# GNN, linear attention and a 30-step FFN on one core: three sums for a next-round tile move from GpSimd to VectorE, the variance goes behind the step's sum

### Which function is being tuned?

```python
xn = layernorm(x)
gnn = relu(segment_sum((xn @ Wg)[src] * w[:, None], dst))
mix = attention(xn)      # no softmax: K, V layer-normed per head of 64, kv = K^T V / N, Q kv, @ Wo^T + bo
x = x + gnn + mix
h = layernorm(x)
for _ in range(30):
    h = h + 0.01 * tanh(h)
    h = h * sigmoid(h)
    h = layernorm(h) * ln_w + ln_b
    h = h @ W.T + b
out = x + h
```

### What was edited?

GpSimd's three additions and ScalarE's three copies go. VectorE makes the three sums straight from PSUM, in the same steps as GpSimd's additions had, right behind `v_low` (and `hot`). ScalarE's copy of the transposed tile, `xb_copy`, moves to the next step and stands ahead of the normalisations instead of behind them. The variance of a step, until now at once behind its statistics, is issued at the end of the step, behind the sum of the next tanh. TensorE's waits on the removed semaphores become waits on `x_summed`, `g_done` and `messages_copied`. Three SBUF buffers go.

```diff
@@ GpSimd
-            def x_sum(i, e):
-                pool.wait_ge(S("x_sum_stored"), i * 16)
-                pool.wait_ge(S("x_normed"), i)
-                pool.wait_ge(S("g_done"), i + EARLY_X + 1)
-                pool.wait_ge(S("attention_copied"), i + 1)
-                pool.tensor_tensor(x_1[0:R], x_r[0:R], g_out[e][0:R], ALU.add).then_inc(S("x_summed"), 1)
-            def g_add_uncovered(j):
...
-            def g_add_x(j, e):
...
-                    if xx and s == B_TAIL:
-                        g_add_uncovered(t * 2 + (EARLY_G - 1))
...
@@ ScalarE
-            def x_copy(i, use):
...
-            def g_sums(j):
...
-            def g_relu(j, use):
...
                     if not (last and s + 1 >= SLOTS):
                         copy_t(n + 1, (h + s + 1) % 2, n)
+                    if xx and s == X_AT[0] + 1:
+                        xb_copy(xb_use(t, 0), True)
+                    if xx and s == B_TAIL + 2:
+                        xb_copy(xb_use(t, 1), False)
+                    if xx and s == X_AT[1] + 1:
+                        xb_copy(xb_use(t, 2), True)
+                    if g and s == A_TAIL + 2:
+                        xb_copy(xb_use(t, 3), False)
                     if not (last and s + 2 >= SLOTS):
                         norm(n + 2, (s + 2) % QUADS, BY_ACT[xx])
-                    if xx and s == X_AT[0]:
-                        xb_copy(xb_use(t, 0), True)
...
@@ VectorE
+            def x_sum(i, e, use):
+                dve.wait_ge(S("x_sum_stored"), i * 16)
+                dve.wait_ge(S("x_normed"), i)
+                dve.wait_ge(S("g_done"), i + EARLY_X + 1)
+                dve.wait_ge(S("xb_multiplied"), use + 1)
+                v.tensor_tensor(x_1[0:R], XB[0:R, 0:D], g_out[e][0:R], ALU.add).then_inc(S("x_summed"), 1)
...
                 quad_stats(q, lane(T, q, unit_tiles(n)), unit_tiles(n), "stats")
+
+            def f_var(n, q):
                 if n < LAST_ROUND:
                     quad_var(q, unit_tiles(n), "stats", n + 1, "variance")
...
+                    if xx and s == B_TAIL:
+                        g_copy(t * 2 + (EARLY_G - 1))
+                    if g and s == A_TAIL:
+                        g_copy(t * 2 + EARLY_G)
+                    if xx and s == B_TAIL + 3:
+                        g_read(t * 2 + (EARLY_G - 1), xb_use(t, 1), g_x[0:R], g_out[1][0:R])
+                    if g and s == A_TAIL + 3:
+                        g_read(t * 2 + EARLY_G, xb_use(t, 3), g_x[0:R], g_out[0][0:R])
...
+                            if s == X_AT[e] + 2:
+                                x_sum(t * 2 + e, e, xb_use(t, 2 * e))
...
                         f_sum(n + QUADS, q, product(b, unit_tiles(n)))
+                    if not (last and s + 4 >= SLOTS):
+                        f_var(n + 4, (s + 4) % QUADS)
@@ TensorE
-                if g == 0 and j > EARLY_G - 1:
-                    pe.wait_ge(S("sums_copied"), j - (EARLY_G - 1))
-                elif g == 0 and j >= 2:
+                if g == 0 and j >= 2:
                     pe.wait_ge(S("messages_copied"), messages_free(j))
```

More of the change, by code:

```diff
@@ L315, in build @@
         g_agg = sb("g_agg", [128, D])
-        g_c = sb("g_c", [128, D])
-        g_r = sb("g_r", [128, D])
-        x_r = sb("x_r", [128, D])
         g_out = [sb(f"g_out{e}", [128, D]) for e in range(2)]
@@ L631, in gather_uncovered @@
                                             compute_op=ALU.add).then_inc(S("u_added"), 16)
-            def x_sum(i, e):
-                pool.wait_ge(S("x_sum_stored"), i * 16)
-                pool.wait_ge(S("x_normed"), i)
-                pool.wait_ge(S("g_done"), i + EARLY_X + 1)
-                pool.wait_ge(S("attention_copied"), i + 1)
-                pool.tensor_tensor(x_1[0:R], x_r[0:R], g_out[e][0:R], ALU.add).then_inc(S("x_summed"), 1)
-            def g_add_uncovered(j):
-                pool.wait_ge(S("g_uncovered_loaded"), j * 16 + 16)
-                pool.wait_ge(S("sums_copied"), j - (EARLY_G - 2))
-                pool.tensor_tensor(g_agg[0:R], g_c[0:R], g_u[0:R], ALU.add).then_inc(S("messages_copied"), 1)
-            def g_add_x(j, e):
[L647 to L650, removed]
             def x_rstd(i):
@@ L698, in f_trip @@
                             gather(t * 2 + (EARLY_G + 1), i, second_tile[-1] if i == second_tile[0] else None)
-                    if xx and s == B_TAIL:
-                        g_add_uncovered(t * 2 + (EARLY_G - 1))
[L701 to L706, removed]
                     for e in range(2):
-                        if xx and s == X_AT[e] + 2:
-                            x_sum(t * 2 + e, e)
                         if xx and s == X_AT[e] + 4:
@@ L769, in xb_copy @@
                 nc.scalar.activation(xb_t[:].rearrange("p b r -> p (b r)"), XB[:, 0:2 * R], ACT.Copy, bias=1.0 if raised else 0.0).then_inc(S("xb_copied"), 1)
-            def x_copy(i, use):
-                act.wait_ge(S("x_summed"), i)
-                act.wait_ge(S("xb_multiplied"), use + 1)
-                nc.scalar.activation(x_r[0:R], XB[0:R, 0:D], ACT.Copy).then_inc(S("attention_copied"), 1)
-            def g_sums(j):
-                act.wait_ge(S("messages_copied"), j)
-                act.wait_ge(S("bursts_multiplied"), bursts_before(j + 1, 0))
-                nc.scalar.activation(g_c[0:R], messages(j), ACT.Copy).then_inc(S("sums_copied"), 1)
-            def g_relu(j, use):
-                act.wait_ge(S("g_done"), j)
-                act.wait_ge(S("xb_multiplied"), use + 1)
-                nc.scalar.activation(g_r[0:R], XB[0:R, 0:D], ACT.Relu).then_inc(S("relu_done"), 1)
             def early_norm(q):
@@ L936, in f_trip @@
                         tanh(n + QUADS, s % QUADS, (h + s) % 2)
[L937 to L944, removed]
             trips_of_f(act, f_trip)
@@ L1339, in _ @@
                         f_stats(n, n)
+                        f_var(n, n)
                 for n in range(3):
@@ L1605, in f_trip @@
                         if s == B_TAIL + 1:
-                            g_transpose(t * 2 + (EARLY_G - 1), "attention_copied", t * 2 + 1)
+                            g_transpose(t * 2 + (EARLY_G - 1), "x_summed", t * 2 + 1)
                         if s == X_AT[1]:
-                            x_transpose(t * 2 + 1, "relu_done", t * 2 + 1)
+                            x_transpose(t * 2 + 1, "g_done", t * 2 + EARLY_G)
                         for k in bursts_at(s + SLOTS)[1]:
@@ L1614, in f_trip @@
                         if s == A_TAIL + 1:
-                            g_transpose(t * 2 + EARLY_G, "attention_copied", t * 2 + 2)
+                            g_transpose(t * 2 + EARLY_G, "x_summed", t * 2 + 2)
                         first_tile, second_tile = bursts_at(s)
```

### What does the profiler show before the change?

The page is one execution under the profiler, slowest core; times in us unless marked ns, Lnnn a source line. Parts: engine busy times, 40 slices in busy tenths (PEclk is TensorE's granted clock), DMA queues, the critical chain, the costliest instruction groups (busy, mean ns, idle before and its releaser), DMA issues.

```text
span 4140.8 us, 82979 instructions
## 1 busy us (share of the span) xinstructions
PE 3677.6 (89%) x30416; PEld 3264.0 (79%) x30416; DVE 3526.9 (85%) x5836; ACT 3421.4 (83%) x5133; POOL 3236.4 (78%) x3829
## 2 busy tenths in 40 slices
PE   0788868989888999999899999999999999999999
PEld 0566557777777888888888888888888888899999
DVE  6777668888888888888988888888888888999998
ACT  3333268888888898998898989988989899999998
POOL 4677788888888888888888888888888886555555
PEclk9999889999999999999999999999999999999999
DMA  8555422222223222222322222223222222100000
GB/s 290 165 158 151 111 83 77 80 78 79 79 78 96 80 81 76 79 82 76 103 81 79 76 81 79 77 79 106 74 79 82 76 78 55 53 1 1 1 1 26
DMA packets 215586, 340.33 MB, mean 82 GB/s; under 512 B 79353, under 2 KB 152695, under 8 KB 215187
## 3 DMA queue, kind: packets, MB, share of 16 engines
q0 software_dynamic: 80960, 219.99, 18.7%
q1 hardware_dynamic: 120126, 83.28, 7.0%
q10 hardware_dynamic: 14100, 31.75, 2.3%
HBM read 298.20 MB, written 36.65 MB: 81 GB/s over the span
## 4 chain that ended last, share of the span: by engine, by line
PE 40%; DVE 30%; ACT 12%; POOL 10%; issue 6%; DMA 1%; ACTq 0%; DVEq 0%; POOLq 0%; SPq 0%
PE MM L1515 21%; PE TR L1507 10%; DVE st L1241 8%; DVE v_low L1281 7%; DVE T L1266 5%; POOL gat_even L614 5%; ACT T L812 4%; PE AGG L1421 4%; ACT T L817 3%; ACT v_high L826 3%; PE MM L1467 2%; POOL rs L582 2%; DVE hot L1149 2%; DVE ve L1246 2%; DVE hot L1146 2%
## 5 line engine op out<-in xcount | busy, mean ns | idle before, releaser
L614 POOL DMA_INDIRECT gat_even<-xn_d,src_cur x1496 | 1511.1, 1010 | 397.5 <-issue 366.9
L1515 PE MATMUL MM<-w_high,v_high 128*128 128x256 f32 x5880 | 1734.1, 295 | 0.0
L1515 PE MATMUL MM<-w_low,v_high 128*128 128x256 f32 x5880 | 1667.6, 284 | 0.0
L1515 PE MATMUL MM<-w_high,v_low 128*128 128x256 f32 x5880 | 1665.7, 283 | 0.0
L1241 DVE BATCH_NORM_STATS2 st<-T 128x6 f32<-128x512 f32 x1470 | 971.6, 702 | 266.4 <-ACT T L812 256.4
L1515 PEld LDWEIGHTS MM<-w_high,v_high 128*128 128x128 f32 x5880 | 1134.6, 193 | 0.0
L1515 PEld LDWEIGHTS MM<-w_low,v_high 128*128 128x128 f32 x5880 | 1133.0, 193 | 0.0
L1515 PEld LDWEIGHTS MM<-w_high,v_low 128*128 128x128 f32 x5880 | 1131.1, 192 | 0.0
L817 ACT ACTIVATE T<-T,sh,rs 128x256 f32<-128x256 f32 x2072 | 1096.2, 596 | 26.6 <-DVE sh L1251 26.6
L1507 PE MATMUL TR<-ident,T 128*128 128x128 f32 x5916 | 832.3, 285 | 272.7 <-DVE v_low L1281 238.2
L1507 PEld LDWEIGHTS TR<-ident,T 128*128 128x128 f32 x5916 | 659.7, 144 | 478.5 <-DVE v_low L1281 375.5
(11 more groups left out here) (206 smaller groups left out, 2694.4 us busy)
## 6 DMA issues: line engine op xcount, KB each, us to landing
gat_even<-xn_d,src_cur POOLq DMA_INDIRECT x1496
a_x<-in_x SPq DMA_DIRECT2D x24, 512.0 KB, 7.7
xn_d<-a_x ACTq DMA_DIRECT2D x24, 512.0 KB, 4.1
out_rows<-x_cur SPq DMA_DIRECT2D x23, 512.0 KB
a_x<-xn_d ACTq DMA_DIRECT2D x20, 512.0 KB, 3.8
x_n<-xn_d SPq DMA_DIRECT2D x80, 128.0 KB
x_d<-x SPq DMA_DIRECT2D x80, 128.0 KB
x_cur<-x_d SPq DMA_DIRECT2D x20, 512.0 KB, 4.0
```

Of the source, the lines that this page charges most:

```text
L614: pool.indirect_dma_start(gat[gathered_in(j)][c][:], None, xn_d, bass.IndirectOffsetOnAxis(ap=src_cur[j % 2][:, c:c + 1], axis=0)).then_in ...
L1515: last = mm(MM[b][0:R, t // 2, t % 2 * D:(t % 2 + 1) * D], rows_, w, start=k == 0, stop=k == len(products) - 1)
```

### How long did it take before?

| | |
|---|---|
| time, median of 3 runs | 4140.76 us (4136.35 to 4142.34) |
| profiled execution | 4142.62 us, its span 4140.8 us |
| busy: PE / DVE / ACT / POOL | 3677.6 / 3526.9 / 3421.4 / 3236.4 us |
| share of the span | 89% / 85% / 83% / 78% |
| chain that ended last | PE 40%, DVE 30%, ACT 12%, POOL 10%, issue 6% |
| mean granted TensorE clock | 0.971 |
| first pass and opening | to about 570 us |
| rounds with side work (40 trips) | 570 to 3554 us |
| last round (10 trips) | from 3554 us |

### Did it help?

Faster: a run takes 2.4% less time than it did.

| | us, median | ratio to before, 95% interval |
|---|---|---|
| before | 4139.4 (4136.4 to 4142.3) | 1 |
| changed | 4040.0 (4039.0 to 4041.4) | 0.976 [0.974, 0.978] |

Faster by 99 us (2.4%), where 120 were forecast (4021 us, range 3960 to 4095).

A forecast was written before the change was run, and what follows sets the result against it. GpSimd was taken to bound the first round, three TensorE idles to lengthen rounds 2 to 4. Savings of 2.8 us over 29 trips (81) and 3.9 over ten (39) made 120: 4021 us, range 3960 to 4095.

The forecast's parts named there:

- part 1: On GpSimd, six additions go from each trip of rounds 2 to 4, taking 4.3 us off its own work.
- part 2: On ScalarE, six copies go from each trip of rounds 2 to 4, saving 1.7 us.
- part 3: On ScalarE, copying the transposed tile one step later removes four waits for TensorE's XB transposes, 2.5 us a trip.
- part 4: On VectorE, six sums from PSUM add 2.0 us a trip (1.7 to 2.5), none in a hot step.
- part 5: On VectorE, the variance behind the sum awaits nothing: plain step 3.80 becomes 3.70 us, saving 1.5 us a trip.
- rival C: Slower: the late variance delays GpSimd's power and VectorE stands at the shift; 4207 us, chance 10%.
- part 6: On VectorE, variances no longer stall behind GpSimd's additions: 1.5 us off a trip, between none and 2.1.
- third idle: TensorE's longest stand in a trip of rounds 2 to 4, at VectorE's 6.98 us step: 0.7 off 2.68 us.
- the slow clock: TensorE's clock falling after its longest idle, 1.5 us a trip; forecast to stay, as idle near 2 us remains.
- rival A: The floor: the third idle shrinks enough that TensorE's clock stays up, saving 1.5 us more; 3971 us, chance 20%.
- Rival B: Half: VectorE's six sums take what the stalls give, only the first round and one idle improve; 4082 us, 20%.
- rival D: Nothing: the time taken off ScalarE and GpSimd was idle elsewhere, hot alone sets the trip; 4141 us, 6%.

The follow-up runs named there:

- e7: The changed kernel with six spare additions a trip on GpSimd, in the steps of the removed ones, read by nobody; 4144.0 us.
- e4: The kernel before with the transposed tile's copy one step later and the late variance, the sums still on GpSimd; 4144.7 us.
- e8: The changed kernel with six spare small copies a trip on ScalarE, in the places of the removed copies; 4042.5 us.
- e2: The changed kernel with ScalarE's copy of the transposed tile back in its old step, behind the normalisations; 4069.6 us.
- e6: The kernel before with only the copy of the transposed tile moved one step later, ahead of the normalisations; 4102.7 us.
- e3: The kernel before with only the three sums moved to VectorE, copy and variance in their old places; 4053.9 us.
- e1: The changed kernel with the variance back in its old place, ahead of the sum; 4004.6 us.
- e5: The changed kernel with the variance early only in the two steps ahead of a hot pair, late elsewhere; 4036.8 us.
- e11: The changed kernel with the variance early, the hot pair split over two steps and the second pair moved earlier; 3959.4 us.

### Why was the prediction right, and where it was wrong?

The direction and the size were right (120 forecast, 99 measured), and the two largest parts, GpSimd's relief and the copy, are confirmed. But one part had the wrong sign, and a saving that the sum left out hid some of that. That these two errors nearly cancelled in rounds 2 to 4 is luck.

1. *GpSimd's additions (part 1).* Right, and more than it was given: e7 and e4 show that this relief is the sums' gain. In rounds 2 to 4, where I called GpSimd "close behind the bound but not on it", it matters as well: with the load back these trips are at 75.3 us (e7) against 72.8.
2. *ScalarE's copies (part 2).* 1.7 us of busy time, correct and without effect (e8).
3. *The copy one step later (part 3).* Right: the wait went whole, and e2, e4, e6 and the step from e3 to e1 price it at 28 to 50 us.
4. *Six sums on VectorE (part 4).* 0.41 us each, forecast 0.42. That they cost the trip nothing follows from e7 and e4: with GpSimd's load equal, the kernels with and without them take the same time (4144.0 and 4144.7).
5. *The variance behind the sum (part 5).* **This is the step that failed.** I credited VectorE with 0.1 us a step; the measured effect is a loss of 16 to 39 us. The pitch on VectorE did shorten, from the second statistics to the next `v_low` 1.94 us before and 1.80 in a median step. But the variance is ready 1.20 us behind the statistics instead of 0.20, and VectorE waits for the power that follows it. I had this as rival C, with its place, and set its price at nothing in rounds 2 to 4 and 0.4 us a trip in the first. Its sign that I named, over 3 us of waiting at the shift in rounds 2 to 4, is there (3.2 us as the mean of the 29 trips). So by one of the two signs that I gave for it the forecast was wrong in these rounds, though its time came. The late variance did not outweigh the rest, so C as a whole did not come.
6. *VectorE's stalls (part 6).* 1.5 us a trip forecast. With the variance early (e1) its 15 rows take 3.3 us instead of 4.7: 1.4. It stalls on beside gathers: in e1 62 of 193 variances that began beside a running gather took over 0.25 us.

In the Trainium skill, VectorE: DVE Perf Modes, section "The DRAIN you can't avoid", the paragraph that the prediction takes against the edit also says that a next instruction that is not held starts earlier. So the overlap in the earlier trace rows doesn't have to disagree with that section, contrary to what I wrote. Going by the row was right, as the shorter pitch (1.80 against 1.94 us) shows.

*The sum.* For the first round I gave 68.2 us a trip; e1 has a mean of 68.15 over eight trips, the changed kernel 70.02. The missing 1.9 x 10 us are the late variance, for which I had left 0.4 a trip, and nearly all of the 21 us between forecast and result. For rounds 2 to 4 the third idle was to shrink from 2.68 to some 2.0 and is 2.31, and I let the slow clock stay. It stayed only in 15 of the 29 trips (before: in all 29). The windows view of the same 32 transposes and matmuls in two trips of the changed kernel, the counterpart of the earlier trace rows:

```profile
2268.55:2272.31 3.76, 3.76 (x32) 3.76 (x33) 3.76 (x7) 3.31 (x6) 2.99 (x4) 1.00 0.40 104
2485.63:2490.92 5.29, 5.29 (x33) 5.29 (x33) 4.21 (x8) 4.19 (x6) 4.53 (x5) 0.68 0.36 99
```

14 x 1.5 = 21 us, an estimate, were thus gained that I had left out. The late variance cost as much in these rounds: e1's 29 trips have a mean of 72.08 us, 0.74 less or 21 us in all, and the clock fell in 3 of them instead of 15. So rival A came by half, rival C's mechanism in part, and the two nearly cancelled there. Rival B's reason (VectorE pays for its sums) is refuted by e3, e4 and e7, rival D by the result.

### What carries over to other kernels?

When engines pass a unit round in a fixed order, ask of each small instruction who is waiting for its result, not how long it takes where it stands: a 0.17 us instruction moved behind a 1.2 us one saved its own engine 0.14 us a step, delayed its result by 1.0 us, and cost 35 us in all. An engine that waits 2 us in a 75 us trip is not free: taking some 4.3 us off it gave 2.5 us a trip in rounds 2 to 4, and putting the load back took them again. If one long step in fifteen sets the longest idle of the bottleneck, spreading it (45 us here, for an edit of a few lines) can be worth more than trimming the average. And an experiment has to be checked in its own trace for having removed what it was to remove: e5 had not.

### What did the runs show of the hardware?

- The length of one idle alone doesn't decide whether the clock falls. Counted over the 29 trips of rounds 2 to 4 by the longest idle before a transpose: 2.68 us, a fall in all 29 (before); 2.31 us, in 15 (changed); 2.52 us, in 13 (e3), yet 2.49 us, in 3 (e1); 0.72 us, in none (e11). What else decides is open.
- A `hot` instruction of VectorE (two inputs from SBUF) that has begun holds GpSimd up: GpSimd's power took 1.73 us instead of 1.04 beside it and its normalisation 1.34 instead of 0.55. GpSimd's additions held up the variance in the same way before. The other way round it is not so: in the kernel before 65 powers began ahead of a `hot` and took 1.04 to 1.05 us, and `hot` took its usual 0.95, as in the rows of e1 below. That whoever starts first isn't held up does not hold in general: in the earlier trace rows the variance begins 0.06 us ahead of the addition and is the one that waits.

```profile
2198.77 1.05 POOL L579 TENSOR_TENSOR rs<-ve,minus_half 128x4 f32<-128x4 f32 x1
...
2199.50 0.95 DVE L1086 TENSOR_TENSOR hot<-d_loc,iota_f 128x768 f32<-128x768 f32 x1
```
